# Position rows sent without a wait, whole-chunk copies of queries and keys, and on-chip moves of the fourth head's rows in a vision-transformer block

### What does this kernel compute?

```python
h = concat(cls_tok, patchify(x) @ W.T + b + pos_embed)      # (64, 37, 192) in f32
# first attention: 8 heads of 96
n = layernorm(h)
q, k, v = (einsum('bse,hed->bhsd', n, w) for w in (w_q, w_k, w_v))
logits = einsum('bhqd,bhkd->bhqk', q, k) * 96 ** -0.5 + pos_bias(rel_emb)
h = h + einsum('bhsd,hde->bse', softmax(logits) @ v, w_o)
# routed block, on layernorm(h)
normed = ln(layernorm(h), g1, b1)
scores = sigmoid(normed @ Wr + br)              # the 6 lowest tokens of each image are routed
attn_out = attention(normed, 12 heads of 16) @ Wo + bo
mix_out = (normed + scores * pooled) @ Wm + bm
h2 = layernorm(h) + where(routed, attn_out, mix_out)
y = h + h2 + gelu(ln(h2, g2, b2) @ W1 + bf1) @ W2 + bf2
```

### Which lines change?

The position rows are padded to 64 rows in memory, so that ScalarE sends them with no wait, and TensorE waits for the memset of the last 32 rows. A chunk of queries and keys is copied whole, 128 rows, by ScalarE (chunks 0, 2, 4) or VectorE (1, 3, 5); SyncE then moves the lower 32 rows by DMA within SBUF into the fourth head's tile. w_o and the loads after it are sent behind the last of these moves. The lists of all engines are reordered.

```diff
-TOKP, GP, PB = 48, GT + 1, 48
+TOKP, GP, PB = 48, GT + 1, 64
-        qk = sb("qk", [D1, H1, 2, LIVE])
+        qk = sb("qk", [128, H1, 2, LIVE])
+        def qk_copied(c):
+            return qk_copied_by[c % 2], c // 2 + 1
...
             sp.dma_start(pos_rows[0:TOKP].rearrange("p (h k) -> p h k", h=H1), windows).then_inc(bias_placed, 16)
+            def move_tail(c):
+                quad, n = divmod(c, QCH)
+                sp.wait_ge(*qk_copied(c))
+                sp.dma_start(qk[n * TAIL:(n + 1) * TAIL, quad * QUAD + QCH], qk[D1:, quad * QUAD + n]).then_inc(qk_tails[quad], 16)
+            for c in range(QCH):
+                move_tail(c)
             rest = slice(CONST["apart"][1], CONST_COLS)
             sp.dma_start(const[:, rest], a["consts"][:, rest]).then_inc(ld_const, 16)
             sp.dma_start(vecs[:], a["vecs"]).then_inc(ld_vecs, 16)
+            for c in range(QCH, CHUNKS):
+                move_tail(c)
             sp.dma_start(w_o[:], a["w_o"]).then_inc(ld_wo, 16)
...
-            act.wait_ge(pos_padded, 2)
             act.dma_start(pos_b[0:PB], a["pos_b"]).then_inc(ld_pos, 16)
...
# ScalarE, copy_qk
-                act.activation(qk[:, c // QCH * QUAD + c % QCH], pair[QK_PAIR[c]][0:D1, :, 0:LIVE], ACT.Copy,
+                act.activation(qk[:, c // QCH * QUAD + c % QCH], pair[QK_PAIR[c]][:, :, 0:LIVE], ACT.Copy,
# ScalarE, order
+            round_w_v()
             keep_h(0)
             round_n1(0)
-            round_w_v()
...
-            copy_v(1, 0)
             round_w_qk(1)
             copy_qk(0)
-            copy_qk(1)
             copy_qk(2)
...
# VectorE, copy_qk
-                dve.tensor_scalar(qk[n * TAIL:(n + 1) * TAIL, c // QCH * QUAD + QCH],
-                                  pair[QK_PAIR[c]][D1:128, :, 0:LIVE], float(D1) ** -0.25, None, ALU.mult).then_inc(qk_copied_dve, 1)
+                dve.tensor_scalar(qk[:, c // QCH * QUAD + c % QCH], pair[QK_PAIR[c]][:, :, 0:LIVE],
+                                  float(D1) ** -0.25, None, ALU.mult).then_inc(qk_copied_by[1], 1)
...
-                dve.memset(pos_b[32:64], 0.0).then_inc(pos_padded, 1)
-                dve.memset(pos_b[64:WIDE], 0.0).then_inc(pos_padded, 1)
+                dve.memset(pos_b[PB:WIDE], 0.0).then_inc(pos_padded, 1)
...
# TensorE, scores
+                    if j == QCH and g == 0:
+                        pe.wait_ge(qk_tails[quad], 16 * QCH)
...
# TensorE, order
             warm_up()
-            fill(2)
             positions(0)
+            positions(1)
             tokens(0, 0)
-            positions(1)
...
             tokens(2, 1)
+            fill(2)
             turn_n1(0)
...
-            values_low(1, 0)
             queries_keys_high(0)
             queries_keys_high(1)
-            queries_keys_high(2)
+            values_low(1, 0)
             queries_keys_low(0)
             queries_keys_low(1)
+            queries_keys_high(2)
             queries_keys_low(2)
+            queries_keys_high(3)
+            queries_keys_low(3)
+            queries_keys_high(4)
+            spread_bias()
+            queries_keys_low(4)
+            scores(0, 0)
+            queries_keys_high(5)
+            queries_keys_low(5)
+            scores(0, 1)
             values_high(2, 0)
             values_low(2, 0)
...
```

More of the change, by code:

```diff
@@ L233, in vit_block @@
         v_done, v_copied = sem("v_done"), sem("v_copied")
-        qk_done, qk_copied_act, qk_copied_dve = sem("qk_done"), sem("qk_copied_act"), sem("qk_copied_dve")
+        qk_done = sem("qk_done")
+        qk_copied_by = [sem("qk_copied_by_act"), sem("qk_copied_by_dve")]
+        qk_tails = [sem(f"qk_tails{q}") for q in range(QUADS)]
         score_done, logits_ready, rowmax_done, exp1_ready, den1_inv_done, probs_ready = (
@@ L438, in _ @@
             ln2(0)
-            outer_residual(0)
             ln2(1)
             by_image(0)
-            outer_residual(1)
             normed(0)
@@ L445, in _ @@
             ln2(2)
+            pool_rows(0)
             by_image(2)
-            outer_residual(2)
-            pool_rows(0)
             add_mix(0)
+            normed(1)
+            normed(2)
             pool_rows(1)
+            outer_residual(0)
             add_mix(1)
             merge(0)
+            outer_residual(1)
             pool_rows(2)
-            normed(1)
+            outer_residual(2)
             add_mix(2)
+            add_h3(0)
             ln3(0)
             merge(1)
-            normed(2)
             merge(2)
-            add_h3(0)
-            add_h3(1)
             ln3(1)
             ln3(2)
+            add_h3(1)
             add_h3(2)
@@ L510, in copy_qk @@
                 act.wait_ge(qk_done, c + 1)
-                act.activation(qk[:, c // QCH * QUAD + c % QCH], pair[QK_PAIR[c]][0:D1, :, 0:LIVE], ACT.Copy,
-                               scale=float(D1) ** -0.25).then_inc(qk_copied_act, 1)
+                act.activation(qk[:, c // QCH * QUAD + c % QCH], pair[QK_PAIR[c]][:, :, 0:LIVE], ACT.Copy,
+                               scale=float(D1) ** -0.25).then_inc(qk_copied_by[0], 1)
             def exponent(quad, g):
@@ L613, in _ @@
             copy_v(0, 1)
-            copy_v(1, 0)
             round_w_qk(1)
             copy_qk(0)
-            copy_qk(1)
             copy_qk(2)
+            copy_v(1, 0)
+            copy_qk(4)
+            exponent(0, 0)
             copy_v(2, 0)
-            copy_qk(3)
-            exponent(0, 0)
-            copy_qk(4)
             exponent(0, 1)
-            copy_qk(5)
             copy_v(1, 1)
+            exponent(0, 2)
             copy_pt(0, 0)
-            exponent(0, 2)
             copy_v(2, 1)
@@ L633, in _ @@
             copy_pt(0, 2)
+            copy_ctx1(0, 1)
             copy_pt(1, 0)
-            copy_ctx1(0, 1)
             copy_pt(1, 1)
@@ L638, in _ @@
             copy_ctx1(1, 0)
+            copy_ctx1(1, 1)
             exponent(1, 2)
-            copy_ctx1(1, 1)
+            exp_score(0)
             copy_pt(1, 2)
@@ L643, in _ @@
             copy_ctx1(1, 2)
-            exp_score(0)
+            exp_score(1)
             copy_k2(0)
-            exp_score(1)
             copy_n2(1)
+            copy_v2(0)
+            wake()
             copy_selected(0)
-            copy_v2(0)
             copy_k2(1)
+            exp_score(2)
             copy_gathered(0)
-            exp_score(2)
-            copy_gathered(1)
             copy_n2(2)
@@ L656, in _ @@
             copy_v2(1)
+            copy_gathered(1)
             copy_k2(2)
@@ L662, in _ @@
             exp_2(1)
+            copy_gathered(2)
             keep_unrouted(0)
-            copy_gathered(2)
-            copy_p2(1)
-            keep_unrouted(1)
             exp_2(2)
             copy_attn2(0)
+            keep_unrouted(1)
+            copy_p2(1)
             copy_p2(2)
-            wake()
+            keep_unrouted(2)
             copy_attn2(1)
-            keep_unrouted(2)
             copy_attn2(2)
@@ L714, in copy_qk @@
                 dve.wait_ge(qk_done, c + 1)
-                n = c % QCH
-                dve.tensor_scalar(qk[n * TAIL:(n + 1) * TAIL, c // QCH * QUAD + QCH],
-                                  pair[QK_PAIR[c]][D1:128, :, 0:LIVE], float(D1) ** -0.25, None, ALU.mult).then_inc(qk_copied_dve, 1)
+                dve.tensor_scalar(qk[:, c // QCH * QUAD + c % QCH], pair[QK_PAIR[c]][:, :, 0:LIVE],
+                                  float(D1) ** -0.25, None, ALU.mult).then_inc(qk_copied_by[1], 1)
             def mask_bias():
@@ L892, in _ @@
             ln1(1)
+            ln1(2)
             split_n1(0)
-            ln1(2)
             split_w_v_a()
@@ L900, in _ @@
             split_w_qk_b(0)
-            copy_qk(0)
             copy_qk(1)
-            copy_qk(2)
             split_w_qk_b(1)
+            copy_qk(3)
             mask_bias()
             softmax_max(0, 0)
-            copy_qk(3)
+            copy_qk(5)
             softmax_max(0, 1)
-            copy_qk(4)
             softmax_norm(0, 0)
-            copy_qk(5)
             softmax_max(0, 2)
+            softmax_norm(0, 1)
             softmax_max(1, 0)
-            softmax_norm(0, 1)
             softmax_norm(0, 2)
@@ L917, in _ @@
             softmax_max(1, 2)
+            negate_br()
             softmax_norm(1, 0)
             softmax_norm(1, 1)
+            residual1(0)
             softmax_norm(1, 2)
-            negate_br()
-            residual1(0)
             ln2(0)
@@ L941, in _ @@
             softmax_2(0)
+            sum_scores(1)
             max_2(1)
-            sum_scores(1)
             q2_by_head(2)
-            softmax_2(1)
             own_ctx2(0)
@@ L948, in _ @@
             sum_scores(2)
-            own_ctx2(1)
+            softmax_2(1)
             softmax_2(2)
             residual2(0)
+            own_ctx2(1)
             own_ctx2(2)
@@ L999, in positions @@
                     pe.wait_ge(ld_pos, 16)
+                    pe.wait_ge(pos_padded, 1)
                 n = rows_of(g)
```

(56 more changed lines are left out.)

### What did one profiled run look like?

The page is one execution under the profiler, slowest core; times in us unless marked ns, Lnnn a source line. Parts: engine busy times, 40 slices in busy tenths (PEclk is TensorE's granted clock), DMA queues, the critical chain, the costliest instruction groups (busy, mean ns, idle before and its releaser), DMA issues.

```text
span 87.0 us, 1717 instructions; the slowest of 8 cores (85.6 to 87.0 us)
## 1 busy us (share of the span) xinstructions
PE 79.6 (91%) x582; PEld 74.1 (85%) x582; DVE 51.8 (60%) x160; ACT 43.9 (50%) x148; POOL 26.2 (30%) x54
## 2 busy tenths in 40 slices
PE   4994997999999999999999999999998999999960
PEld 5984995869999998989999997999986779999940
DVE  3000008998298999898208789998897968210030
ACT  0500000889882599799693143556546276635100
POOL 6920005200430000000000759646269699100000
PEclk9999999999999999999999999999999999999999
DMA  1989999822279999910000000000000000010011
GB/s 16 242 171 259 285 203 278 206 63 52 26 137 274 273 235 250 242 58 8 0 0 0 0 8 0 0 0 0 0 8 4 0 0 0 0 39 8 0 37 28
DMA packets 3894, 7.41 MB, mean 85 GB/s; under 512 B 1023, under 2 KB 2119, under 8 KB 3886
## 3 DMA queue, kind: packets, MB, share of 16 engines
q1 hardware_dynamic: 3758, 7.14, 33.6%
q10 hardware_dynamic: 128, 0.17, 1.0%
HBM read 6.97 MB, written 0.34 MB: 84 GB/s over the span
## 4 chain that ended last, share of the span: by engine, by line
issue 35%; PE 28%; POOL 10%; ACT 10%; DMA 7%; DVE 6%; ACTq 0%; POOLq 0%; DVEq 0%
PE pair L1271 7%; PE pair L1281 7%; DMA pos_b<-in_pos_b 7%; PE pair L1012 6%; POOL rstd L371 2%; POOL w_qk_lo L432 2%; PE pair L1255 2%; ACT w_qk_hi L495 2%; POOL mix_t L417 2%; PE pair L1001 1%; ACT v L507 1%; POOL qk L404 1%; POOL rstd L372 1%; PE pair L1214 1%; ACT n_hi L502 1%
## 5 line engine op out<-in xcount | busy, mean ns | idle before, releaser
L371 POOL TENSOR_TENSOR rstd<-ve,power 111x1 f32<-111x1 f32 (+1 forms) x3 | 2.0, 660 | 25.0 <-DVE ve L758 25.0
L519 ACT ACTIVATE logits<-logits,neg_rowmax 111x111 f32<-111x111 f32 (+1 forms) x24 | 8.8, 368 | 0.6 <-DVE neg_rowmax L737 0.6
L1148 PE MATMUL pair<-w_o,ctx_t 96*111 96x192 f32 (+1 forms) x48 | 8.7, 327 | 0.0
L970 PE MATMUL pair<-warm 128*96 128x128 f32 x36 | 7.0, 374 | 1.1 <-DVE warm L863 1.1
L692 DVE BATCH_NORM_STATS2 stats<-pair 111x6 f32<-111x192 f32 (+1 forms) x3 | 1.1, 360 | 11.2 <-PE pair L1012 11.2
L1148 PEld LDWEIGHTS pair<-w_o,ctx_t 96*111 96x111 f32 (+1 forms) x48 | 7.3, 165 | 0.2
L970 PEld LDWEIGHTS pair<-warm 128*96 128x96 f32 x36 | 6.5, 242 | 1.1 <-DVE warm L863 1.1
L1271 PE MATMUL pair<-qk,w_ff 96*128 96x111 f32 (+1 forms) x48 | 6.8, 299 | 0.0
L479 ACT COPY h<-pair 111x192 f32<-111x192 f32 (+1 forms) x3 | 0.8, 316 | 11.7 <-DVE n L704 11.7
L1271 PEld LDWEIGHTS pair<-qk,w_ff 96*128 96x128 f32 x48 | 6.6, 191 | 0.1
L1281 PE MATMUL pair<-w_ff,x_t 128*111 128x192 f32 (+1 forms) x36 | 6.4, 327 | 0.0
(11 more groups left out here) (165 smaller groups left out, 210.7 us busy)
## 6 DMA issues: line engine op xcount, KB each, us to landing
w_ff<-in_w_ff SPq DMA_DIRECT2D x2, 576.0 KB, 11.4
w_qk_a<-in_w_qk_a SPq DMA_DIRECT2D x2, 384.0 KB, 10.3
w_back<-in_w_back SPq DMA_DIRECT2D x1, 720.0 KB, 9.6
w_tok<-in_w_tok SPq DMA_DIRECT2D x2, 288.0 KB, 5.3
w_o<-in_w_o SPq DMA_DIRECT2D x1, 576.0 KB, 7.0
x_t<-in_x_t SPq DMA_DIRECT2D x2, 277.5 KB, 6.9
ln_rows<-in_ln_rows SPq DMA_DIRECT2D x1, 420.0 KB, 8.3
w_v_a<-in_w_v_a SPq DMA_DIRECT2D x1, 384.0 KB, 9.5
```

Source lines behind the costliest of these rows:

```text
L371: pool.tensor_tensor(rstd2[0:n, g, 1:2], ve2[0:n, g, 1:2], power[0:n, 0:1], ALU.pow).then_inc(rstd2_done, 1)
L519: act.activation(exp1[0:n, u, at], logits[0:n, u, at], ACT.Exp, bias=neg_rowmax[0:n, u, j:j + 1], accum_out=den1[0:n, u, j:j + 1]).then_in ...
L970: pe.matmul(out[0:WIDE, 0:128], warm[:], warm[:, 0:32].unsqueeze(1).broadcast_to([128, 4, 32]), start=True, stop=True)
L1148: mm = pe.matmul(bank(WO_BANK[g], n, 0, E), ctx1_t[:, hd, live(g)], w_o[:, hd], start=(hd == 0), stop=(hd == H1 - 1))
```

### How fast was the old version?

| what | value |
|---|---|
| time, median of 3 runs | 88.56 us (88.52 to 90.14) |
| profiled execution, its own time | 88.83 us |
| its span, slowest core | 87.0 us (all cores 85.6 to 87.0) |
| granted TensorE clock | full in every slice, on all cores |
| TensorE matmul busy (PE) | 79.6 us, 91% |
| TensorE weight load busy (PEld) | 74.1 us, 85% |
| VectorE busy (DVE) | 51.8 us, 60% |
| ScalarE busy (ACT) | 43.9 us, 50% |
| GpSimd busy (POOL) | 26.2 us, 30% |
| ScalarE copies of 96 rows (L511) | 6, 654 ns each |
| VectorE copies of 32 rows (L716) | 6, 776 ns each |
| load of w_o | 576 KB, 7.0 us from issue to landing |

### What did the forecast say?

The prediction took TensorE to bound the kernel and summed 88.56 - 1.4 (start) + 0.2 (new wait) - 0.3 (small gaps) = 87.0 us. Its range was 86.0 to 88.1 us.

### What happened to the run time?

Slower: a run takes 2.6% more time than it did.

| | before | changed |
|---|---|---|
| time, median of 4 runs | 89.35 us (88.52 to 90.37) | 90.95 us (90.47 to 91.11) |
| ratio, 95% interval | | 1.026 [1.0225, 1.0295] |
| profiled execution, its own time | 88.83 us | 91.11 us |
| spans of the 8 cores in it | 85.6 to 87.0 us | 85.7 to 87.3 us, and core 7 at 89.1 us |

A forecast was written before the change was run, and what follows sets the result against it.

The forecast's parts named there:

- The clock was taken as given: Whole kernel: TensorE's clock was called full throughout; the sum had no term for its fall.
- TensorE bounds the kernel: Whole kernel: TensorE is busy 79.6 of 87.0 us, so lighter copies and middle order changes bring little by themselves.
- The position rows land 1.1 us earlier, and the tokens start as much earlier: Start: rows sent near 0.75 us land near 6.5 us instead of 7.64, gaining about 1.1 us.
- w_v is there at 13.5 us and is rounded in idle time of ScalarE, which makes the gain 1.4 us in all: Start: w_v rounded ahead of n1 ends TensorE's wait for w_v_both some 0.3 us earlier still, 1.4 us in all.
- The moves of the fourth head's rows cost a wait of 0.2 us: Behind the third chunk's copy: the DMA move makes TensorE wait 0 to 0.5 us, taken as 0.2 us.
- the way to 90.5 us: Strongest counter-case: moves wait in their queue or w_o lands late, stopping TensorE 3 to 4 us; chance of slower 0.06.
- The small gaps in the middle may give back 0.3 us: Middle of the kernel: TensorE's small idle gaps may give back 0.3 us.

The follow-up runs named there:

- the norm put back: The changed kernel with the filler early, and on VectorE softmax_norm(1,2) put back ahead of residual1(0): 89.84 us, ratio 1.015 [1.012, 1.018].

### Why was the prediction wrong?

The prediction was 87.0 us, about 1.5 us faster, with 6% for slower; measured was a ratio of 1.026 on 90.95 us.

**The clock was taken as given: this step failed, and it decided the outcome.** The prediction said that TensorE's clock "is full throughout" and carried that over to a reordered list, so its sum has no term for a fall of the clock. The main cause of the measured loss is that one or two cores fall to half of their clock (from 61.4 to 68.3 us in the profiled execution), because the reordering moved two filler matmuls, which work on zeros, from about 60.5 to about 63.5 us on the median core. With them alone put back, the changed kernel took 89.13 us instead of 90.52 us on the same chip, and its ratio to the kernel before fell from 1.018 to 1.006. None of its 11 executions had a core with a mean clock near 0.96; 4 of 6 executions of the changed kernel on that chip had, and all 4 of the first measurement. The granted clock of 0.50 there is the lower of the two levels, 1.2 GHz for 2.4 GHz. In the 3 us ahead of the fall TensorE did partly thin work: groups of 18 and 21 columns (queries2, gather) between wider ones, with PE busy 1.98 of 2 us. That the thin work is why the filler is needed there is likely, but no run shows it. A busy share near full says nothing of the clock. The Trainium skill, TensorE: Matmul & The Clock Gate, section "Part 1: The HAM clock gate", says that "the default state is throttled, and activity releases the throttle", and that the monitor does not start anew with a kernel. By that the cores hit would change from execution to execution, and here they do (7, then 0 and 6, 5 and 7, 0 and 7).

**TensorE bounds the kernel: right.** TensorE was busy 91% of the span before and 94% after, the latter in part through the slower clock.

**The position rows land 1.1 us earlier, and the tokens start as much earlier: the size came out by luck.** The prediction gave the rows the old 5.8 us from issue to landing and so put them near 6.5 us. They took 2.8 to 4.2 us and landed at 3.6 to 4.9 us, on the median core 3.1 us earlier than before. But TensorE then still has warm-up matmuls in its list until about 5.5 us, and on most cores its first position products run at half the later pace. Core 7 of the changed kernel, stretches of 1 us (PE, PEld, DVE, ACT, POOL, then the clock as recorded, DMA share, GB/s):

```profile
6.00:7.00 1.00, 1.00 (x5) 0.97 (x5) 0.00 (x0) 0.00 (x0) 0.00 (x0) 1.00 0.85 207
7.00:8.00 1.00, 1.00 (x8) 0.96 (x7) 0.00 (x0) 0.00 (x0) 0.00 (x0) 1.00 1.00 284
```

The record gives a clock of 1.00 there, as the table of the kernel before does for every slice, but its first entry on this core is at 6.8 us. Until then the position products start 0.32 us apart, behind it 0.16 us. So of 3.1 us the last token product keeps 1.1 us on the median core, 12.9 us instead of 14.0 us. On the slowest core with a full clock it is 14.0 us instead of 14.5 us: it waits 1.6 us for patches. The time is that of the slowest core.

**w_v is there at 13.5 us and is rounded in idle time of ScalarE, which makes the gain 1.4 us in all: the step that failed in the sum.** Only the first part, w_v_a, is there by then. The rounding step also takes w_v_b, which is sent behind it and lands at 14.65 us in the changed kernel's trace; ScalarE, taken in order, then rounds n1 only at 15.6 us, though TensorE had turned it at 13.8 us. TensorE's wait for w_v_both ends at 18.6 us, and by the median core the gain there is 0.8 us, not 1.4. With the start alone changed the kernel came to 0.999 [0.996, 1.002] of the time before: the term of 1.4 us was worth nothing in the time of the slowest core.

**The moves of the fourth head's rows cost a wait of 0.2 us: nothing was seen.** They land in 2.0 us in the median, and no wait of TensorE for them shows. w_o, sent at 31.3 us on core 7, lands at about 36.1 us, and its first product starts at 39.0 us: the way to 90.5 us that the prediction named, with the moves stuck in their queue or w_o landing late, did not happen. That its time is near the measured one is chance. The whole-chunk copies and the moves were not run apart from the new order.

**The small gaps in the middle may give back 0.3 us: the middle takes 0.6 us.** Everything but the start, with the filler early, came to 1.011 of the time before. On cores with a full clock most of the loss lies at 65 to 71 us. Core 0 is a fair pair: its last token product starts at 13.6 us in both kernels, its feed-forward at 70.3 us before and 71.1 us after. TensorE of that core, before:

```profile
66.22 0.49 PE L1248 MATMUL pair<-w_back,ctx_t 96*96 96x192 f32 x2
66.54 0.49 PE L1249 MATMUL pair<-w_back,ctx_t 97*96 97x192 f32 x2
...
67.43 0.58 PE L1255 MATMUL pair<-attn,sel_t 96*111 96x192 f32 x2
...
69.33 0.36 PE L1262 MATMUL pair<-const,n 111*96 111x111 f32 x2
69.89 0.55 PE L1255 MATMUL pair<-attn,sel_t 96*74 96x192 f32 x2 [0.20 <-ACT attn L595]
```

and after:

```profile
68.26 0.57 PE L1256 MATMUL pair<-w_back,ctx_t 96*96 96x192 f32 x2 [0.44 <-DVE ctx_t L845]
68.66 0.49 PE L1257 MATMUL pair<-w_back,ctx_t 97*96 97x192 f32 x2
69.10 0.57 PE L1256 MATMUL pair<-w_back,ctx_t 96*96 96x192 f32 x2
69.50 0.49 PE L1257 MATMUL pair<-w_back,ctx_t 97*96 97x192 f32 x2
69.83 0.49 PE L1263 MATMUL pair<-attn,sel_t 96*111 96x192 f32 x2
70.16 0.35 PE L1270 MATMUL pair<-const,n 111*96 111x111 f32 x2
```

VectorE of that core, after:

```profile
65.61 0.34 DVE L851 TENSOR_TENSOR w_tok<-pair,h 111x192 f32<-111x192 f32 x1
...
67.69 0.52 DVE L845 TENSOR_REDUCE ctx_t<-qk 96x36 f32<-96x216 f32 x1
```

VectorE now does residual2(0) (from 65.6 us) ahead of own_ctx2(1) (until 68.2 us; before, it was done at 65.5 us). So project2(1), whose products read ctx_t (L1248 and L1249 before, L1256 and L1257 after), starts at 68.3 us instead of 66.2 us, waits 0.44 us, and scatter(1), which reads attn and sel_t, slides from 67.4 to 69.8 us. The turn of n3(0), which opens the feed-forward, stands behind all of that in the new list: 70.2 us instead of 69.3 us. That this order is the 0.6 us is read from the two traces; it was not put back by itself.

Together: the start gave 0, the rest took 0.6 to 1.1%, and the late filler the greater part of the 2.6% (where both were run on one chip, 1.2 of 1.8 percentage points). What makes the late filler so harmful in the new order stays open: in the old order, with the filler moved late and nothing else, 1 of 10 executions had a core at such a mean clock, and the time was 1.001 [0.996, 1.005] of the time before.

### What carries over to other kernels?

Fillers that keep the clock are part of a schedule: when a list of TensorE is reordered, see where they stand in it, and look at the granted clock of every core over several executions, not at the busy share. A step that takes two loads is ready when the later one lands, and putting it ahead in an engine's list makes everything behind it wait for that load. On eight cores a gain counts only on the slowest core, so look there first, above all where loads set the start.

### What did the hardware show that was not expected?

**The wait for the position rows costs a clock too.** With the old start, in which the position rows are sent behind two memsets, a core often runs the first tokens at half clock. In the kernel with all but the start changed, core 1 waits 1.9 us for the rows, and then (columns as above):

```profile
6.00:7.00 1.00, 0.00 (x0) 0.00 (x0) 0.00 (x0) 0.00 (x0) 0.00 (x0) 1.00 0.97 185
7.00:8.00 1.00, 0.66 (x3) 0.64 (x4) 0.00 (x0) 0.00 (x0) 0.00 (x0) 0.77 0.89 271
8.00:9.00 1.00, 1.00 (x5) 0.95 (x4) 0.00 (x0) 0.00 (x0) 0.00 (x0) 0.50 0.99 291
...
10.00:11.00 1.00, 1.00 (x5) 0.83 (x4) 0.00 (x0) 0.00 (x0) 0.00 (x0) 0.53 0.95 258
11.00:12.00 1.00, 1.00 (x8) 1.00 (x7) 0.00 (x0) 0.00 (x0) 0.00 (x0) 1.00 1.07 209
```

Such a core has a mean clock of 0.981 and a span of about 88 to 90 us. In the four profiled executions with the old start the four cores that waited 1.90 to 1.97 us for the rows fell, and the 28 cores that waited 1.57 us or less did not. On the two chips that showed no third clock (below) in their profiled executions this happened in 21 of 40 executions of the kernel before, 6 of 10 with only the filler moved and 5 of 8 with all but the start changed; with the new start in 1 of 33 (the changed kernel, the early filler, the norm put back, the start alone). By the medians over all executions the start alone took 88.69 us against 89.79 us, which the ratio of 0.999 does not show, so it is worth having for a reason that the prediction did not see. The Trainium skill, TensorE: Matmul & The Clock Gate, section "Part 1: The HAM clock gate", gives the lower clock to an idle TensorE. The trace agrees in that TensorE had stood still for 1.9 us before this fall; before the fall at 61.4 us it had not, with 1.97 of 2 us busy.

**A third clock.** On one further chip, where pairs of cores had mean clocks near 0.96 in the kernel before as well, such cores were granted 0.81 in dense stretches, here core 5 of the kernel with the start alone changed:

```profile
26.00:28.00 2.00, 2.00 (x16) 1.80 (x15) 1.60 (x2) 0.47 (x1) 0.00 (x0) 0.85 0.93 231
28.00:30.00 2.00, 2.00 (x18) 2.00 (x17) 1.90 (x4) 0.91 (x3) 0.00 (x0) 0.81 1.10 273
```

It held until 36.9 us there, with TensorE busy all the while. The Trainium skill, TensorE: Matmul & The Clock Gate, section "Seeing it yourself", tells of a current limit at 13/16 of the clock, which is 0.81 and agrees, and that it takes a whole die. In this profiled execution cores 4 and 5 had it from 26 us and cores 6 and 7 only from 30 us, cores 0 to 3 did not have it, and the profiled executions on the two other chips, with the same eight busy cores, show none; the measurement decides.
